# Layer 3: maximum in pieces of 2, 4 and 2 chunks; results, the turning of maxima and the scale's broadcast at new places in their queues

**Trace summary.** One profiled execution on the slowest core, in us unless ns is written; L12 is line 12 of the kernel. 1 busy time (PEld: TensorE's weight loads), 2 busy tenths in 40 slices (PEclk: granted clock), 3 DMA queues, 4 the chain that ended last, 5 costly groups with the idle time before them and its releaser, 6 DMA issues. The chain is left out here.

```text
span 1420.0 us, 19450 instructions
## 1 busy us (share of the span) xinstructions
PE 1212.6 (85%) x6034; PEld 937.5 (66%) x6034; DVE 988.3 (70%) x1982; ACT 626.4 (44%) x1136; POOL 329.9 (23%) x282
## 2 busy tenths in 40 slices
PE   0989999999999999866369799999966999999985
PEld 0666767676767676644138688888954777777763
DVE  5868696969696868252876965555545888888785
ACT  1124434343434353432354445555643456555452
POOL 3120413132322212122142233333312111111000
PEclk9989999999999999978559999999987999999998
DMA  4321121212212101000120211111033222122100
GB/s 131 119 60 60 60 75 60 74 59 65 69 45 89 45 30 60 30 16 15 70 88 32 89 60 60 60 53 36 1 93 86 67 67 81 47 61 73 34 15 30
DMA packets 55592, 84.07 MB, mean 59 GB/s; under 512 B 13005, under 2 KB 45789, under 8 KB 51189
## 3 DMA queue, kind: packets, MB, share of 16 engines
q1 hardware_dynamic: 48608, 75.12, 17.4%
q10 hardware_dynamic: 6932, 8.30, 1.7%
HBM read 74.75 MB, written 8.65 MB: 59 GB/s over the span
## 5 line engine op out<-in xcount | busy, mean ns | idle before, releaser
L1444 DVE TENSOR_TENSOR hid_lo<-hid,hid_hi 128x512 fp32r<-128x512 f32 x128 | 93.5, 734 | 100.2 <-ACT hid_hi L1346 99.9
L1345 ACT ACTIVATE hid<-bank 128x512 f32<-128x512 f32 x128 | 76.4, 597 | 140.8 <-PE bank L1268 140.8
L1285 PE MATMUL bank<-w2hi,hid_hi 128*128 128x256 f32 x512 | 131.1, 288 | 4.5 <-ACT hid_hi L1346 4.5
L1939 PE MATMUL bank<-hc_part,taps 128*128 128x512 f32 x504 | 133.9, 411 | 0.0
L1285 PE MATMUL bank<-w2lo,hid_hi 128*128 128x256 f32 x512 | 129.7, 285 | 0.0
L413 ACT ACTIVATE hid<-bank 128x512 f32<-128x512 f32 x64 | 38.1, 596 | 191.2 <-PE bank L747 188.0
L747 PE MATMUL bank<-hg_part,wproj 128*128 128x512 f32 x384 | 115.1, 435 | 8.5 <-DVE hg_part L586 5.0
L1939 PEld LDWEIGHTS bank<-hc_part,taps 128*128 128x128 f32 x504 | 95.1, 193 | 23.4 <-issue 2.7
L1285 PEld LDWEIGHTS bank<-w2hi,hid_hi 128*128 128x128 f32 x512 | 98.8, 193 | 15.5 <-ACT hid_hi L1346 7.7
L747 PE MATMUL bank<-du_part,wfc 128*128 128x512 f32 x384 | 105.9, 417 | 0.3 <-DVE mean_r L603 0.3
L747 PE MATMUL bank<-xa_part,w 128*128 128x512 f32 x384 | 100.9, 402 | 4.5 <-DVE xa_part L723 4.2
(11 more groups left out here) (255 smaller groups left out, 2693.9 us busy)
## 6 DMA issues: line engine op xcount, KB each, us to landing
w1raw<-in_L_ffn_w SPq DMA_DIRECT2D x8, 1024.0 KB, 5.5
w2raw<-in_L_ffn_w SPq DMA_DIRECT2D x8, 1024.0 KB, 4.8
w1e<-in_L_ffn_w SPq DMA_DIRECT2D x8, 1024.0 KB, 4.8
w2e<-in_L_ffn_w SPq DMA_DIRECT2D x8, 1024.0 KB, 4.8
places_b<-places SPq DMA_DIRECT2D x32, 256.0 KB, 4.6
xc<-in_xp SPq DMA_DIRECT2D x32, 129.0 KB, 2.1
xu<-in_xp SPq DMA_DIRECT2D x32, 128.0 KB, 2.3
xd<-in_xp SPq DMA_DIRECT2D x32, 128.0 KB, 2.3
```

Source lines behind the costliest of these rows:

```text
L1285: nc.tensor.matmul(sums_of(place, i), hid_hi[:, g % 2, i * P:(i + 1) * P], wpart[:, c, :], start=c == 0 and i % 2 == 0 and wpart is w2hi, ...
L1345: nc.scalar.activation(hid[:, g % 2, :], bank[g % 2][:], ACT.Gelu_apprx_tanh)
L1444: nc.vector.tensor_tensor(hid_lo[:, g % 2, :], hid[:, g % 2, :], hid_hi[:, g % 2, :].bitcast(F32), ALU.subtract).then_inc(lo_ready, 1)
L1939: return nc.tensor.matmul(out, lhsT, rhs, start=start, stop=stop)
```

**Timings so far.**

| | before |
|---|---|
| median of 3 runs | 1421.48 us (1419.47 to 1424.09) |
| profiled execution, its own time | 1421.85 us |
| span of the profiled execution | 1420.0 us |
| busy, share of the span | PE 85%, DVE 70%, ACT 44%, POOL 23% |
| granted TensorE clock, mean | 0.93 |

**Reference program.**

```python
def act_quant(x):
    scale = 127.0 / clip(max(abs(x), axis=-1), 1e-05)
    return clip(round(x * scale), -128, 127) / scale
def bit_linear(x, w):            # w: ternary weights
    return einsum('bsd,hd->bsh', act_quant(x), weight_quant(w))

h = bit_linear(x, w1)            # 256 -> 1024 hidden
h = depthwise_conv1d(h, conv_w, conv_b)      # 3 taps along the sequence
h = silu(h)
out = x_residual + bit_linear(h, w2)         # 1024 -> 256
```

**Patch.** The first piece of the maxima has 2 chunks instead of 3 and the middle one 4 instead of 3. On VectorE, the first piece moves forward, between the fourth scaled chunk and `lower_hidden(3)`, and `result` moves from the end of the body to before `lower_input`. On TensorE, `turn_largest` comes after both halves of `put_back`, and `spread_scale` after `first_product(2)` instead of before it.

```diff
-            PARTS = (slice(0, 3), slice(3, 6), slice(6, HC))
+            PARTS = (slice(0, 2), slice(2, 6), slice(6, HC))
 ...
                 tail(times_scale, 3)
+                back(largest, 0)
                 back(lower_hidden, 3)
 ...
                 back(outer_taps, 7)
-                back(largest, 0)
+                tail(result)
                 front(lower_input)
                 back(largest, 1)
                 back(join, 1)
-                tail(result)
 
             schedule(dve, body)
 ...
                 front(put_back, 0)
+                front(put_back, 1)
                 tail(turn_largest)
-                front(put_back, 1)
                 for c in range(HC):
                     if c == 6:
                         tail(second_product)
                         front(turn_input)
                     if c < CV:
                         back(convolve, c)
-                    if c == 0:
-                        tail(spread_scale)
                     if c + 2 < HC:
                         back(first_product, c + 2)
                     if c == 0:
+                        tail(spread_scale)
                         front(turn)
```

**Outcome.** Faster: a run takes 0.59% less time than it did.

| | before | changed |
|---|---|---|
| median of 7 runs | 1421.26 us (1419.47 to 1424.25) | 1414.29 us (1410.36 to 1416.72) |
| ratio, 95% interval | | 0.9941 (0.9921 to 0.9960) |
| profiled execution, its own time | 1421.85 us | 1410.36 us |
| span | 1420.0 us | 1408.6 us |

The kernel became 7.0 us faster, 0.6%, where 20 us (1402, range 1395 to 1411) were forecast. The direction is right, the size is not. The profiled execution of the changed kernel happens to be its fastest, so its span flatters the change: the spans differ by 11.4 us.

A forecast was written before the change was run, and what follows sets the result against it. VectorE's late join, with TensorE's wait and slow clock behind it, was taken to bound layer 3. Six pairs at 2.7 to 3.1 us (16 to 19) plus 2.4 us for the last two tails gave about 20 us: 1402 us, range 1395 to 1411.

The forecast's parts named there:

- What bounded the stretch: Layer 3, end of a pair: VectorE's full queue sets the join; TensorE idles 2.06 us, then 3.8 us at clock 0.56.
- The gain of one such pair, 2.7 to 3.1 us: Layer 3, pair whose tail meets a back and a front: TensorE 3.0 us earlier at the convolution, some 0.3 us lost.
- the most that a pair could give back: TensorE in a period of 40.70 us: about 2 us of idleness and 1.7 us of slow clock, 3.7 us at most.
- Six pairs at that price: Layer 3, pairs whose tail meets both a back and a front: 2.7 to 3.1 us, six times, 16 to 19 us.
- The VectorE tail gets 1.2 us shorter: VectorE, end of a pair: first reduction leaves the tail, middle piece grows 0.7 us, last join ends 1.2 us earlier.
- The VectorE moves are needed for the gain: VectorE tail: without the first reduction, the last join ends 1.2 us earlier and TensorE finds the maxima ready.
- The last two tails gain 1.2 us each: Last two tails of layer 3: they gain VectorE's 1.2 us only, 2.4 us together.
- The early reduction holds back `lower_hidden(3)` by some 0.3 us: VectorE: two-chunk reduction, 1.22 us, waits for the second gate, `lower_hidden(3)` queues behind; some 0.3 us of it shows.
- The forecast's way to a slower kernel: At `lower_hidden(3)`: lower clock moves behind the new gap, 3 us lost again, 1 us more a pair: 1428 us; slower 0.02.
- Spreading the scale later is neutral: TensorE, `spread_scale` after `first_product(2)`: no change in time, its input is there about when the first product ends.

**Why the prediction had the direction right and the size wrong.**

The main cause of what was measured: TensorE's new order fills its wait and brings the gain, and the reduction of four chunks, 3.87 us where the forecast had 2.6, takes most of what the change could gain away again. With TensorE's order alone the kernel took 1408.42 us against 1421.96 before on the same chip (-13.5 us). With the VectorE moves as well, but pieces of 2, 3 and 3 chunks, it took 1403.62 us (-18.3 us); with the change as it stands, pieces of 2, 4 and 2, it took 1415.60 us (-6.4 us). VectorE's side alone, with its piece of four, took 1427.17 us (+5.2 us).

- **What bounded the stretch.** The prediction said that TensorE waits 2.06 us for VectorE's last join ahead of turning the maxima, and that the work behind it then runs at the lower clock level, 1.2 GHz (a granted clock of 0.56 over 3.8 us). That is right for four of the five turnings that had this wait: behind the third, 16 matmuls of `put_back` took 3.44 us against 2.06 us at the full clock. The Trainium skill, page "TensorE: Matmul & The Clock Gate", section "What's actually happening", gives exactly these two levels; in the stretch at 0.56 the trace shows 0.72 over the first microsecond and 0.50 over the rest. With `put_back(1)` ahead of the turning, the granted clock was 1.00 and a period in the middle of layer 3 took 37.87 us, where it had been 40.68.

- **The gain of one such pair, 2.7 to 3.1 us.** The 2.8 us measured lie inside it, partly by luck. The forecast had the maxima ready when TensorE came to them; they were not, and 0.67 us of the wait stayed. Where the wait was gone, with pieces of 2, 3 and 3, the same pair gained 3.9 us (36.75 instead of 40.68), more than the 3.7 us which the prediction called the most that a pair could give back. So the price of a pair was sized too low, and the wait that stayed hid it.

- **Six pairs at that price.** This step failed. The prediction multiplied the price of one pair by six. In the trace before, two of the six periods were 39.24 and 39.13 us long, three 40.7 and one 40.14: behind the same 2.06 us wait, the second turning was followed by 16 matmuls in 2.16 us, at a clock of 1.00, the third by 16 in 3.44 us, at 0.55 for most of it. There was no slow clock to win back in the first two, and they gave 0.72 and 1.26 us. The six together gave 13.2 us, where 16 to 19 were forecast.

- **The VectorE tail gets 1.2 us shorter.** This step failed, and it is the one that costs the most. The sum took 0.7 us for a fourth chunk, by the line through 1.22 us for two chunks and 1.91 us for three. The reduction of four took 3.87 us, so the last join came 6.52 instead of 5.99 us after `lower_input`: later, not earlier. With three chunks in that very place the reduction took 1.92 us, the join came after 5.25 us, TensorE was busy 36.66 of a period of 36.75 us, and the kernel took 1403.62 us, 12.0 less than the changed one on the same chip. That is about the time which the prediction gave for the change, though by a luckier sum than it looks: the six periods gained 2.2 to 4.1 us each there, and not 2.7 to 3.1. The Trainium skill, page "VectorE: DVE Perf Modes", gives VectorE's clock as 0.96 GHz (section "Specifications") and has `tensor_reduce` in the 1× mode alone (section "The perf-mode tier table (the rule you actually need)"), which is one result a cycle (section "Mode 1× (REGULAR) — the baseline"). An estimate from these, at one element a cycle, is 1.07, 1.6 and 2.1 us for two, three and four chunks. Two and three chunks took 14 to 21% more than that (1.22 to 1.27 and 1.91 to 1.94 us), four took 1.7 to 1.8 times as much (3.64 to 3.87 us), and the measurement decides.

- **The VectorE moves are needed for the gain.** The sum counted taking the reduction and the results out of the tail as what makes the maxima ready in time. Not so for most of it: with TensorE's order alone, both halves of `put_back` end 6.0 us after `lower_input`, and the old tail ends there too, after 6.0 us. At most 0.16 us of the wait was left in the middle of the layer, and the period was 37.48 us, less than with the whole change. But the moves are not worthless: without a piece of four chunks they brought another 4.8 us (1403.62 against 1408.42 us), and the period fell to 36.75 us.

- **The last two tails gain 1.2 us each.** Wrong. In the last but one, the row reduction behind the turning began 7.7 us after `lower_input`, where it had begun after 7.1. The period that ends in the last tail lost 1.33 us: with no later pair to prepare, VectorE sat idle 1.26 us for the second product, because the results now stand first in its queue, and only then came the reduction, 3.65 us long, which before had filled that very wait. With pieces of 2, 3 and 3 this period still lost 0.5 us, so 0.8 of the 1.33 went with the piece of four; what of the rest is the new order and what the larger last piece is not shown. From the first pair's `lower_input` to the row reduction behind the first turning the changed kernel took 46.67 us, 0.85 us more than the 45.82 of the one before; with pieces of 2, 3 and 3 it was 45.79, so the loss there is the four-chunk reduction's. Together: 13.2 - 1.3 - 0.85 - 0.1 elsewhere = 10.9 us from the start of layer 3's first pair, where 20 were forecast.

- **The early reduction holds back `lower_hidden(3)` by some 0.3 us, and in the worst case moves the slow clock there.** It does wait, 1.87 us for the second gate, but behind it TensorE had no gap worth counting: with pieces of 2, 3 and 3, where the same wait stood (1.98 us), it was idle 0.09 us in a whole period (36.75 less 36.66), at a granted clock of 1.00. So nothing of it showed, and the clock did not move there. The forecast's way to a slower kernel was thus not the one that was met; what was met is VectorE's side with its piece of four chunks, which alone lengthened the wait from 2.06 to 2.56 us and the kernel by 5.2 us.

- **Spreading the scale later is neutral.** Nearly. In the trace of the changed kernel the weight load of the broadcast waited 0.41 us for the scales in each of five middle pairs, as the scales still come after the late turning. This move was not run alone, so what it is worth is not shown.

- **What stays open.** By the traces layer 3 is 10.9 and 10.6 us shorter; by the medians the kernel gained 7.0 and 6.4. The 4 us between lie ahead of layer 3, if the executions without a trace are like those with one. Its first `lower_input` starts anywhere from 1079.3 to 1088.8 us in six traces, though the code up to there is one and the same; of the 6.1 us between the two traces of the changed kernel, 2.9 were there 40 us after the start. Whether the changed kernel is really later there than the others, or the draw of 11 runs was poor, isn't settled by these runs. Nor is why the four-chunk reduction is slow.

**What to carry to other kernels.**

When an engine waits for a result at one place of its queue, look first at what stands behind the wait and needs nothing of it: moving that ahead cost nothing here and brought 13.5 us, while the rearrangement of the busy engine that was to deliver earlier lost 5.2 us alone. What lost was the size of one piece and not the rearrangement: with three chunks in place of four, it brought 4.8 us more on top of the 13.5. Read the price of a repeated stage from every one of its periods and not from one, above all where the clock is part of the price. A duration for a new size, taken from a line through two smaller ones, is a guess until measured, and the sum should carry its failure as a rival.

**What was not expected of the hardware.**

A `tensor_reduce` with maximum of absolute values over 2, 3 and 4 chunks, 512 results each, fp32, elements to be reduced 2 KB apart, took 1.22 to 1.27, 1.91 to 1.94 and 3.64 to 3.87 us: 1.2, 1.25 and 1.8 to 1.9 ns an element. The step from 3 to 4 chunks doubles the time. It did so in all 8 pairs, and the work beside it made little difference (3.65 us in the last pair of the changed kernel, where TensorE was idle for most of it). Other distances between the elements were not tried.

The same wait, 2.04 to 2.06 us, was followed by the full clock behind the second turning of maxima and by the lower one behind the next four. With VectorE's side alone it was the same: a wait of 2.55 us, then 16 matmuls in 2.15 us; one pair later a wait of 2.53 us, then 16 in 3.54 us. What a wait costs in clock is not a property of the wait alone.
